# A graph-attention layer with sparse neighbours: new orders of steps on four engines, and the second feed-forward product issued in two halves

**Profiler page.** How to read it: one execution, slowest core, us unless ns; L and a number is a source line. 1 busy time by engine, 2 the same in 40 slices (tenths; PEclk the granted TensorE clock), 3 DMA queues, 4 the chain that set the end, 5 groups by cost and what they waited for, 6 DMA issues and landing times.

```text
span 115.0 us, 1630 instructions; the slowest of 8 cores (110.6 to 115.0 us)
## 1 busy us (share of the span) xinstructions
PE 94.2 (82%) x442; PEld 69.7 (61%) x442; DVE 70.0 (61%) x217; ACT 52.6 (46%) x135; POOL 47.4 (41%) x69
## 2 busy tenths in 40 slices
PE   0709999997979645999959999999999998999600
PEld 0104276655646325868835767968898896899400
DVE  2007584976998079498988999886672454140240
ACT  3212210581342214490563544976777976617310
POOL 4000403093722905269609917757036802920500
PEclk9999999999999997699999999999999999999996
DMA  2999999999999940894021001000000000020020
GB/s 43 291 208 280 310 322 339 338 352 292 239 249 273 275 162 9 296 348 177 0 46 51 6 3 46 0 0 0 0 6 0 0 0 0 0 95 2 6 94 9
DMA packets 3712, 14.85 MB, mean 129 GB/s; under 512 B 626, under 2 KB 1650, under 8 KB 2420
## 3 DMA queue, kind: packets, MB, share of 16 engines
q1 hardware_dynamic: 2976, 13.11, 35.7%
q0 software_dynamic: 576, 1.57, 6.6%
q10 hardware_dynamic: 148, 0.02, 0.2%
HBM read 14.17 MB, written 0.52 MB: 128 GB/s over the span
## 4 chain that ended last, share of the span: by engine, by line
PE 44%; DMA 26%; DVE 16%; issue 5%; SPq 3%; ACT 2%; POOL 0%; DVEq 0%; POOLq 0%
DMA adjb<-in_adj 17%; PE ps L1089 12%; PE ps L1076 11%; DMA work<-in_x,idx 9%; DVE raw L656 6%; PE ps L1022 5%; PE ps L1015 5%; PE ps L1005 3%; PE ps L1059 3%; PE ps L1046 2%; SPq L307 1%; PE ps L935 1%; DVE st L793 1%; PE ps L994 1%; SPq L313 1%
## 5 line engine op out<-in xcount | busy, mean ns | idle before, releaser
L656 DVE FIND_INDEX8 raw<-ones,adjb 128x8 uint32<-128x2056 int32 x8 | 18.3, 2294 | 0.0
L1076 PE MATMUL ps<-h1T,w 128*128 128x128 f32 x128 | 15.4, 276 | 0.0
L502 ACT ACTIVATE work<-adjb 128x2048 uint8<-128x2048 int32 x8 | 15.3, 1917 | 0.1
L1076 PEld LDWEIGHTS ps<-h1T,w 128*128 128x128 f32 x128 | 15.0, 192 | 0.3 <-ACT h1T L565 0.2
L388 POOL DMA_INDIRECT work<-in_x,raw x4 | 4.2, 1050 | 18.6 <-DVE raw L656 13.4
L530 ACT COPY work<-ps 128x256 f32<-128x256 f32 x12 | 4.5, 376 | 12.7 <-PE ps L994 12.7
L935 PE MATMUL ps<-qk_b,ident 128*128 128x256 f32 x30 | 9.7, 467 | 0.0
L1005 PE MATMUL ps<-wqkv,work 128*128 128x256 f32 x32 | 8.8, 400 | 0.7 <-ACT Vs L514 0.7
L994 PE MATMUL ps<-ident,work 128*128 128x128 f32 x24 | 4.8, 282 | 5.3 <-DMA work<-in_x,idx 3.4
L388 POOL DMA_INDIRECT work<-in_x,near_idx x4 | 4.1, 1016 | 12.2 <-DVE near_idx L676 8.8
L1015 PE MATMUL ps<-wqkv,work 128*128 128x256 f32 x32 | 9.0, 414 | 0.0
(11 more groups left out here) (138 smaller groups left out, 194.7 us busy)
## 6 DMA issues: line engine op xcount, KB each, us to landing
adjb<-in_adj SPq DMA_DIRECT2D x8, 1024.0 KB, 19.3
w<-in_w1T SPq DMA_DIRECT2D x1, 1024.0 KB, 6.4
w<-in_w2T SPq DMA_DIRECT2D x1, 1024.0 KB, 9.9
wqkv<-in_wqkvT SPq DMA_DIRECT2D x1, 768.0 KB, 13.1
xTs<-in_xT SPq DMA_DIRECT2D x1, 512.0 KB, 14.2
xr<-in_x_own SPq DMA_DIRECT2D x1, 512.0 KB, 27.9
out_rows<-ob SPq DMA_DIRECT2D x4, 128.0 KB, 2.3
wo<-in_woT SPq DMA_DIRECT2D x1, 256.0 KB
```

Source lines behind the costliest of these rows:

```text
L502: nc.scalar.activation(junk, adjb[:, i * UW:i * UW + HALF], ACT.Square, accum_out=sq[:, i:i + 1]).then_inc(squared, 1)
L656: nc.vector.max_index(raw[:, t, b * FOUND:(b + 1) * FOUND], ones8[:, :], adjb[:, i * UW:(i + 1) * UW]).then_inc(found, 1)
L1076: ins = nc.tensor.matmul(dst[:, j * P:(j + 1) * P], w1[:, k, c * P:(c + 1) * P], h1T[:, k, :], start=(k == 0), stop=(k == KD - 1))
```

**Starting point.**

- time, median of 3 runs: 116.03 us (115.83 to 116.19)
- profiled execution: 116.72 us
- its span on the slowest core (core 3): 115.0 us
- spans of the 8 cores: 112.7, 114.4, 110.6, 115.0, 113.6, 111.0, 113.7, 111.1 us
- busy on core 3: PE, DVE, ACT, POOL: 94.2, 70.0, 52.6, 47.4 us
- granted TensorE clock, core 3, mean: 0.976
- the same from 44.30 to 54.20 us: 0.83

**Computes.**

```python
mask = adj + eye(n)                                   # about 2 neighbours per row of 4096, and itself
q, k, v = (h @ W.T + b for each of Wq, Wk, Wv)        # 8 heads of 32, D = 256
scores = where(mask == 0, -1e9, q.k / sqrt(32))
ctx = softmax(scores) @ v
h1 = layer_norm(h + ctx @ Wo.T + bo, ln1_g, ln1_b)
ff = relu(h1 @ W1.T + b1) @ W2.T + b2                 # 256 -> 1024 -> 256
out = layer_norm(h1 + ff, ln2_g, ln2_b)
```

**Patch.** The lists of steps of TensorE, ScalarE, VectorE and GpSimd are replaced by new ones; the loads keep their order. `keep` stands 15 times in TensorE's list before and 6 times after. `ff2` becomes two steps, each of half of its products, so that other steps can stand between the halves.

```diff
--- before.py
+++ after.py
@@ -25,39 +25,38 @@
 
 
 TENSOR_STEPS = steps("""
-    qk_over:0 tail_over:0 keep:0 keep:0 keep:0
-    keep:0 keep:0 keep:0 prefix:0 own_kv:0 list:0 own_q:0 turn:0.0 own_kv:1 own_q:1 own_kv:2 turn:0.1 keep:0 keep:0 keep:0 keep:0 prefix:1
-    own_q:2 own_kv:3 turn:1.0 spread_T:0 list:1 own_q:3 qx:0 near_k:0.0 turn:0.2 keep:0 rest_kv:0 spread_T:1 near_k:0.1
-    turn:1.1 near_v:0.0 turn:1.2 keep:0 near_v:0.1 back:0 near_k:1.0 mxe:0 rest_kv:1 qx:1 ctx:0 prefix:2 near_v:1.0
-    near_v:1.1 near_k:1.1 turn:2.0 list:2 keep:0 keep:0 ctxT:0 turn:3.0 near_k:2.0 turn:2.1 back:1 wo:0 near_k:2.1 turn:2.2 mxe:1
-    keep:0 spread_T:2 rest_kv:2 prefix:3 qx:2 near_v:2.0 list:3 turn:3.1 near_v:2.1 qx:3 ctx:1 h1T:0 spread_T:3 near_k:3.0
-    ff1:0.0 back:2 ctxT:1 near_k:3.1 turn:3.2 mxe:2 wo:1 ff1:0.1 rest_kv:3 ctx:2 ff2:0 ctxT:2 h1T:1 near_v:3.0 back:3
-    wo:2 mxe:3 ff1:1.0 ff1:1.1 near_v:3.1 h1T:2 ctx:3 ff2:1 ctxT:3 ff1:2.0 wo:3 ff1:2.1 h1T:3 flags:0 ff2:2 ff1:3.0
-    ff1:3.1 ff2:3
+    qk_over:0 tail_over:0 prefix:0 own_kv:0 list:0 turn:0.0 own_q:0 own_kv:1 turn:0.1 own_q:1 own_kv:2 own_q:2
+    own_kv:3 keep:0 prefix:1 own_q:3 list:1 keep:0 keep:0 near_k:0.0 turn:1.0 spread_T:0 keep:0 near_k:0.1 qx:0
+    near_v:0.0 turn:0.2 rest_kv:0 spread_T:1 near_k:1.0 turn:1.1 near_v:0.1 near_k:1.1 back:0 turn:1.2 mxe:0 keep:0
+    prefix:2 rest_kv:1 ctx:0 near_v:1.0 qx:1 turn:2.0 list:2 near_k:2.0 ctxT:0 turn:3.0 keep:0 near_v:1.1 back:1 wo:0
+    turn:2.1 mxe:1 turn:2.2 spread_T:2 near_k:2.1 rest_kv:2 qx:2 prefix:3 near_v:2.0 turn:3.1 near_v:2.1 qx:3 h1T:0
+    list:3 ctx:1 spread_T:3 near_k:3.0 ff1:0.0 near_k:3.1 ctxT:1 back:2 ff2:0.0 mxe:2 wo:1 turn:3.2 ff1:0.1 rest_kv:3
+    ctx:2 near_v:3.0 ff2:0.1 ctxT:2 back:3 h1T:1 near_v:3.1 wo:2 mxe:3 ff1:1.0 ff1:1.1 ctx:3 ff2:1.0 h1T:2 ff2:1.1
+    ctxT:3 ff1:2.0 wo:3 ff1:2.1 ff2:2.0 h1T:3 ff2:2.1 flags:0 ff1:3.0 ff1:3.1 ff2:3.0 ff2:3.1
 """)
 SCALAR_STEPS = steps("""
-    qk:0 tail:0 own:0 turn:0.0 square:0.0 own:1 turn:0.1 own:2 turn:1.0 own:3 spread_T:0 qx:0 turn:0.2 rest_kv:0
-    spread_T:1 turn:1.1 turn:1.2 square:3.0 exp_near:0 exp_rest:0 square:3.1 rest_kv:1 qx:1 turn:2.0 ctxT:0 turn:3.0
-    turn:2.1 square:1.0 turn:2.2 spread_T:2 exp_near:1 exp_rest:1 rest_kv:2 qx:2 root1:0 turn:3.1 qx:3 h1T:0
-    spread_T:3 ff1:0.0 ctxT:1 exp_near:2 square:2.0 exp_rest:2 turn:3.2 ff1:0.1 root1:1 rest_kv:3 square:1.1 ctxT:2
-    h1T:1 root2:0 root1:2 exp_rest:3 exp_near:3 ff1:1.0 ff1:1.1 h1T:2 square:2.1 square:0.1 ctxT:3 ff1:2.0 root1:3
-    ff1:2.1 h1T:3 root2:1 ff1:3.0 ff1:3.1 root2:2 root2:3
+    qk:0 tail:0 own:0 turn:0.0 own:1 own:2 square:0.0 own:3 turn:0.1 turn:1.0 spread_T:0 square:2.1 qx:0 turn:0.2
+    rest_kv:0 spread_T:1 turn:1.1 square:2.0 exp_near:0 turn:1.2 exp_rest:0 rest_kv:1 qx:1 turn:2.0 ctxT:0 square:0.1
+    turn:3.0 turn:2.1 turn:2.2 spread_T:2 exp_near:1 square:3.1 rest_kv:2 root1:0 qx:2 exp_rest:1 turn:3.1 qx:3 h1T:0
+    square:3.0 spread_T:3 ff1:0.0 ctxT:1 exp_near:2 square:1.1 exp_rest:2 turn:3.2 ff1:0.1 root1:1 rest_kv:3
+    square:1.0 ctxT:2 h1T:1 exp_rest:3 root2:0 exp_near:3 ff1:1.0 root1:2 ff1:1.1 h1T:2 ctxT:3 ff1:2.0 root1:3 ff1:2.1
+    root2:1 h1T:3 ff1:3.0 ff1:3.1 root2:2 root2:3
 """)
 VECTOR_STEPS = steps("""
     find:0.0 find:0.1 near_key:0 rest_keys:0 pairs:0 find:1.0 index:0 find:1.1 near_key:1 rest_keys:1 find:2.0 pairs:1
-    bk_score:0 find:2.1 near_key:2 index:1 rest_keys:2 find:3.0 near_prod:0 rest_score:0 place:0 near_score:0 max:0
-    less:0 bk_score:1 less_rest:0 weigh_near:0 weigh_rest:0 find:3.1 ctxn:0 pairs:2 near_prod:1 index:2 rest_score:1
-    place:1 near_score:1 max:1 less:1 near_key:3 bk_score:2 rest_keys:3 less_rest:1 weigh_near:1 pairs:3 norm1:0
-    bk_score:3 weigh_rest:1 nh:0 near_prod:2 index:3 rest_score:2 place:2 ctxn:1 near_score:2 max:2 less:2 less_rest:2
-    near_prod:3 weigh_near:2 norm1:1 weigh_rest:2 near_score:3 nh:1 rest_score:3 place:3 ctxn:2 norm2:0 max:3 norm1:2
-    less:3 less_rest:3 nh:2 weigh_rest:3 weigh_near:3 ctxn:3 norm2:1 flags:0 norm1:3 nh:3 flags2:0 norm2:2 norm2:3
+    find:2.1 bk_score:0 near_key:2 index:1 near_prod:0 near_score:0 rest_keys:2 find:3.0 rest_score:0 bk_score:1
+    place:0 near_prod:1 max:0 less:0 bk_score:2 less_rest:0 weigh_near:0 weigh_rest:0 find:3.1 pairs:2 ctxn:0 index:2
+    rest_score:1 place:1 near_score:1 max:1 less:1 near_key:3 less_rest:1 rest_keys:3 weigh_near:1 norm1:0 pairs:3
+    bk_score:3 nh:0 weigh_rest:1 near_prod:2 near_score:2 index:3 ctxn:1 rest_score:2 place:2 max:2 less:2 near_prod:3
+    less_rest:2 near_score:3 weigh_rest:2 weigh_near:2 norm1:1 nh:1 ctxn:2 rest_score:3 place:3 max:3 norm2:0 less:3
+    less_rest:3 norm1:2 weigh_rest:3 flags:0 weigh_near:3 nh:2 ctxn:3 norm2:1 norm1:3 nh:3 flags2:0 norm2:2 norm2:3
     norm2b:3
 """)
 GPSIMD_STEPS = steps("""
-    near:0.0 near:0.1 near:1.0 q_add:0 rest:0 own:0 near:1.1 q_add:1 q_bk:0 q_bk:1 near:2.1 rest:1 bias_x:0
-    rest_prod:0 near:3.0 near:2.0 weigh_own:0 add_rows:0 rest_prod:1 q_add:2 q_add:3 q_bk:2 own:1 rest:2 near:3.1
-    q_bk:3 bias_x:1 weigh_own:1 own:2 add_rows:1 rest_prod:2 rest:3 own:3 bias_b2:0 weigh_own:2 bias_x:2 add_rows:2
-    bias_x:3 rest_prod:3 residual:0 weigh_own:3 residual:1 add_rows:3 residual:2 residual:3 affine:0 affine:1 affine:2
+    near:0.0 near:0.1 q_add:0 near:1.0 q_bk:0 own:0 rest:0 near:1.1 q_add:1 own:1 q_add:2 q_add:3 bias_x:0 bias_x:1
+    bias_x:2 rest:1 near:2.0 near:2.1 rest_prod:0 q_bk:1 near:3.0 q_bk:2 weigh_own:0 add_rows:0 q_bk:3 rest_prod:1
+    rest:2 near:3.1 own:2 bias_b2:0 own:3 weigh_own:1 add_rows:1 rest_prod:2 rest:3 weigh_own:2 residual:0 bias_x:3
+    add_rows:2 rest_prod:3 residual:1 weigh_own:3 add_rows:3 residual:2 affine:0 affine:1 residual:3 affine:2
 """)
 LOADS = steps("""
     adj:0.0 adj:0.1 wqkv:0 xT:0 adj:1.0 adj:1.1 adj:2.0 adj:2.1 wo:0 x_own:0 adj:3.0 adj:3.1 w1:0 w2:0
@@ -254,7 +253,7 @@
         def after_context(t, names):
             v = T + t
             return [s for s in [("ctxT", v), ("wo", v), ("norm1", v), ("root1", v), ("nh", v), ("residual", v), ("h1T", v)] +
-                    [("ff1", v, i) for i in range(HU)] + [("ff2", v), ("norm2", v), ("root2", v), ("affine", v), ("norm2b", v)] if s[0] in names]
+                    [("ff1", v, i) for i in range(HU)] + [("ff2", v, i) for i in range(HU)] + [("norm2", v), ("root2", v), ("affine", v), ("norm2b", v)] if s[0] in names]
 
         in_ring = ("spread_T", "qx", "turn", "rest_kv", "ctxT", "h1T", "ff1")
         ring_steps = [s for s in TENSOR_STEPS + [s for t in range(T) for s in after_context(t, in_ring)] if s[0] in in_ring]
@@ -1077,17 +1076,19 @@
                                                start=(k == 0), stop=(k == KD - 1))
                 ins.then_inc(ring_done, 1)
 
-            def ff2(v):
+            def ff2(v, i):
+
                 pe.wait_ge(w2_in, 16)
-                if v > 0:
-                    pe.wait_ge(z_ready, v)
-                else:
-                    pe.wait_ge(own_read, T)
-                for i in range(HU):
-                    pe.wait_ge(ring_read, ring("ff1", v, i) + 1)
-                    for c in range(i * U, (i + 1) * U):
-                        ins = nc.tensor.matmul(ff2_p, hid[v % 2][:, c, :], w2[:, c, :], start=(c == 0), stop=(c == KF - 1))
-                ins.then_inc(ff2_done, 1)
+                if i == 0:
+                    if v > 0:
+                        pe.wait_ge(z_ready, v)
+                    else:
+                        pe.wait_ge(own_read, T)
+                pe.wait_ge(ring_read, ring("ff1", v, i) + 1)
+                for c in range(i * U, (i + 1) * U):
+                    ins = nc.tensor.matmul(ff2_p, hid[v % 2][:, c, :], w2[:, c, :], start=(c == 0), stop=(c == KF - 1))
+                if i == HU - 1:
+                    ins.then_inc(ff2_done, 1)
 
             def flags(_):
                 pe.wait_ge(bad_ready, 1)
```

**Forecast.** Bounds: the chain to tile 2's packed gather until 60 us, then nearly gapless TensorE until 108.3. Terms -3.1 + 0.9 - 0.5 - 0.5 = -3.2 us, taken as -3.0: 113.0 us, range 111.2 to 115.5.

**Effect.** The kernel now needs 3.7% less time.

The changed kernel takes 112.72 us in the median of four runs (111.49 to 119.49). The kernel before, run again beside it, takes 116.11 us in the median of four. The ratio of the two is 0.963 with a 95% interval of 0.953 to 0.972: about 4.3 us of 116.

A forecast was written before the change was run, and what follows sets the result against it.

The forecast's parts named there:

- The index of tile 2 comes 3.1 us earlier, by filling VectorE's wait ahead of the search: VectorE before the search at 40.98: tile 0's near product and scores fill 3.3 us idle; gather's index 3.1 us earlier.
- That it follows from VectorE's moves: VectorE's reordered scores and list, with TensorE's earlier key and value products returning tile 0's score sooner: index 3.1 us earlier.
- Behind the gather: one key product of 0.9 us to pay, a keep of 0.5 and the tail's 0.5 to gain, in sum about nothing: TensorE after tile 2's packed gather: near key product costs 0.9 us; one keep less gains 0.5, the tail 0.5.
- The wait at the normalised tile 3 goes: TensorE's tail at 96.97: first half of the third tile's second product fills the 0.53 us wait.
- Slower by a lower clock with 6 keeps instead of 15 (117.5 us): TensorE before 44 us does less, so the clock stays low longer or later: 117.5 us; slower by over 0.3%, chance 0.11.

The follow-up runs named there:

- VectorE's part: Kernel before with tile 0's near product and scores ahead of the last but one search, tile 2's list, index and near gather earlier; TensorE's list unchanged: ratio 1.022.
- the early key product: Kernel before with those VectorE and GpSimd moves, plus TensorE's near_k:0.1 right behind near_k:0.0 instead of behind spread_T:1: ratio 0.995 (0.989 to 1.001).

**Why the prediction was right in its time, and where a step of it failed.**

The forecast was 113.0 us (111.2 to 115.5); the changed kernel took 112.7, with a ratio of 0.963 to the kernel before. The direction and the place of the gain held; of the terms that gave its size, one was far too small. The main cause: VectorE's waits between the index of tile 1 and that of tile 2 fell from 3.2 to 0.9 us in the mean of the cores, because the near product and scores of tile 0 now run in the hole ahead of the last but one search, and what they need comes late on two cores only, by 0.5 and 1.1 us. The packed gather of tile 2 starts 2.7 us earlier, and from its index to the end the way is nearly fixed. The second cause is the halves of the second products, without which TensorE would wait 1.4 us more in the new order. Both are shown by putting them back one at a time into the changed kernel: the end of TensorE's work came 1.2 us later with the scores behind the search again, and 1.7 us later with the products whole. The remaining 1.4 of the 4.3 us are not shown singly.

- **The index of tile 2 comes 3.1 us earlier, by filling VectorE's wait ahead of the search.** It came 2.7 us earlier in the mean (53.6 to 50.9), and 4.0 from slowest core to slowest. The forecast read core 3, where the hole was 3.3 us; in the mean of the cores it was 2.0. With tile 0's near product and scores put back behind the search, the two last searches were 8.9 us apart instead of 6.5 and the end came 1.2 us later. The mechanism is confirmed. The list of tile 2 gained too: before, VectorE waited 0.3 to 1.5 us for it on five cores, since on TensorE it stood behind a gather that GpSimd issued late; only one core does now, for 0.35. That is 0.5 us of the 2.3 in the mean, the hole 1.6. The forecast had not named it.
- **That it follows from VectorE's moves.** The forecast charged the 3.1 us to VectorE's list and gave TensorE's earlier products a helping part. That is too little: the same moves in the old kernel, with TensorE's list left alone, gave no gain (ratio 1.022, 0.994 to 1.050), because the near product waited 2.35 us for a key product; and in the changed kernel one TensorE step of 0.87 us put back to its old place gave 1.008 and took the whole gain: the last but one search started 4.6 us later, and 1.5 us more were lost behind the last one, where the granted clock was 0.50.
- **Behind the gather: one key product of 0.9 us to pay, a keep of 0.5 and the tail's 0.5 to gain, in sum about nothing. This is the step that failed.** The way from the index of tile 2 to the end became 1.6 us shorter (52.7 to 51.1). The mis-sized term is the halves: counted as the 0.53 us wait at the normalised tile 3, they are worth 1.9 us in the changed kernel. With the second products whole the way was 52.9 us, and TensorE waited 0.71 + 0.19 + 0.53 = 1.43 us more. The rest of that sum was nearly right: the new order without the halves is 0.2 us longer than before, where the forecast had 0.4. The 0.71 lies at tile 2's maximum. The profile before does not show it, since other products stood there; it arises once they are moved forward, and the halves fill what the new order opens. So against the kernel before TensorE's waits behind this index fell by 0.4 us only, from 1.2 to 0.8; why the way without the halves is only 0.2 us longer than before, although it has 2.3 us of waits, stays open.
- **The wait at the normalised tile 3 goes.** Yes: 0.5 us on every core before, none on any core after, and the way from there to the end went from 11.8 to 11.1 us.
- **Slower by a lower clock with 6 keeps instead of 15 (117.5 us).** It did not come. One core of eight fell to the lower clock near 44 us before and after, and with 15 keeps put back into the changed kernel three of eight did, with the same mean end (101.9 against 102.0 us). With parts of the change put into the kernel before, it was none to three of eight with 15 keeps, and five with 11 and the score's way back moved early. Each is one profiled execution, so whether keeps guard the clock stays open. The page "TensorE: Matmul & The Clock Gate" of the Trainium skill, Part 1, has the clock follow how busy the array has recently been, looked at by a window that runs free of the kernel; the traces fit this in that the changed kernel's row reads 0.55 on one core and 1.00 on the seven others from 44 to 47 us.

What stays open: how much of the rest belongs to ScalarE's and GpSimd's lists. They were not put back by themselves. That they matter is shown only from the other side: with the halves added to the old kernel beside VectorE's part and the early key product, TensorE waited 1.40 us for VectorE and 1.22 us for ScalarE behind its counts of 1.9 us, and the ratio was 1.026; with the score's way back moved early and four keeps less too, VectorE waited 2.2 us for exponentials behind a count, and it was 1.029. With VectorE's part and the early key product alone it was 0.995. The gain of 3.7% therefore is that of a set of lists, and cannot be split into shares that add up.

**What to carry to other kernels.**

On engines that run fixed lists in order, a wait can be filled only with steps whose inputs are there by then: before moving a step into one, look up in the other engines' timelines when each of its producers ends, and move those too. Otherwise the wait just changes its place; here the same moves gave no gain without the matching producers, and were part of 3.7% with them. And a long step that nobody needs soon (here a 1.9 us count) is harmless only behind the work that hides it: check it again whenever that work is shortened or moved.

**What the runs showed of the hardware.**

The first own products of the changed kernel took 3.76 us for four instead of 1.96, after 3.2 us without work, while the granted clock in the stretches' rows reads 1.00 there. Later in a span four such products took 3.76 us where the row reads 0.50. So early in a span compare the durations of like products, and do not go by the row alone. And a gather issued at 43.56 us, beside 2 MB of weights on their way, took 9.18 us to land, where one of the same size at 56.35 us, behind them, took 3.80 before. One issued at 43.10 us beside the same weights took 7.69 us in the kernel before. No run takes the weights away, so that they are the reason is not shown.
